# A four-stage attention and feed-forward kernel: every engine's calls written out in one order, and half of the last feed-forward moved into the last ten attention steps

**Trace summary.** One profiled execution on the slowest core, in us unless ns is written; L12 is line 12 of the kernel. 1 busy time (PEld: TensorE's weight loads), 2 busy tenths in 40 slices (PEclk: granted clock), 3 DMA queues, 4 the chain that ended last, 5 costly groups with the idle time before them and its releaser, 6 DMA issues.

```text
span 362.0 us, 6580 instructions
## 1 busy us (share of the span) xinstructions
PE 322.4 (89%) x2256; PEld 283.5 (78%) x2268; DVE 253.1 (70%) x775; ACT 232.9 (64%) x538; POOL 210.6 (58%) x309
## 2 busy tenths in 40 slices
PE   5688889959999999979999989799999999997982
PEld 4566566747889998868989977788999999776872
DVE  1699889886976755867876567777766776464565
ACT  3688876476675778696557878665675665733431
POOL 2579968964755754645695445559657659522000
PEclk9899999999999999999999999999999999999999
DMA  6992340340000000000000000000000000000012
GB/s 177 352 376 70 91 144 0 97 167 2 0 2 2 2 0 2 0 2 0 4 1 2 0 2 0 3 1 2 0 2 3 0 2 1 3 0 0 2 47 70
DMA packets 9873, 14.71 MB, mean 41 GB/s; under 512 B 1136, under 2 KB 7280, under 8 KB 9840
## 3 DMA queue, kind: packets, MB, share of 16 engines
q1 hardware_dynamic: 9312, 13.77, 11.7%
q0 software_dynamic: 528, 0.52, 0.5%
HBM read 12.85 MB, written 1.05 MB: 38 GB/s over the span
## 4 chain that ended last, share of the span: by engine, by line
PE 48%; ACT 22%; DVE 12%; POOL 7%; issue 7%; DMA 3%; SPq 0%; POOLq 0%; DVEq 0%; ACTq 0%
PE pb L1192 30%; ACT sm L629 6%; PE pb L1445 4%; PE pb L1581 4%; ACT pT_hi L635 3%; POOL sm L432 2%; DMA wraw<-in_wo 2%; PE pb L1269 2%; ACT L629 2%; PE pb L1595 2%; DVE umax L928 2%; ACT uqT L614 2%; ACT q_hi L624 2%; POOL xn L366 2%; ACT L604 1%
## 5 line engine op out<-in xcount | busy, mean ns | idle before, releaser
L432 POOL TENSOR_SCALAR sm<-sm,srec,mask_all 128x256 f32<-128x256 f32 x128 | 69.8, 562 | 70.8 <-DVE srec L987 70.7
L629 ACT ACTIVATE sm<-sm,smin 128x256 f32<-128x256 f32 x128 | 63.4, 506 | 0.1
L635 ACT ACTIVATE pT_hi<-pb 128x512 fp32r<-128x512 f32 x64 | 34.6, 594 | 18.9 <-PE pb L1445 18.9
L1192 PE MATMUL pb<-ctx_hi,q_hi 128*128 128x256 f32 x128 | 37.1, 290 | 10.4 <-DVE q_lo L972 10.4
L981 DVE CUSTOM_DVE_ANT_0 sm<-pb,mask_all 128x256 f32<-128x256 f32 x128 | 46.3, 417 | 0.0
L992 DVE TENSOR_TENSOR pT_lo<-pb,pT_hi 128x512 fp32r<-128x512 f32 x64 | 41.1, 683 | 3.6 <-ACT pT_hi L635 3.4
L639 ACT ACTIVATE oT_hi<-pb 128x512 fp32r<-128x512 f32 x32 | 19.1, 596 | 33.7 <-PE pb L1192 33.6
L1192 PE MATMUL pb<-xT_hi,m_hi 128*128 128x256 f32 x128 | 38.7, 302 | 0.0
L1192 PE MATMUL pb<-n_hi,oT_hi 128*128 128x256 f32 x128 | 38.1, 297 | 0.0
L996 DVE TENSOR_TENSOR oT_lo<-pb,oT_hi 128x512 fp32r<-128x512 f32 x32 | 22.0, 688 | 23.0 <-ACT oT_hi L639 22.8
L1192 PEld LDWEIGHTS pb<-ctx_hi,q_hi 128*128 128x128 f32 x128 | 24.0, 187 | 16.9 <-DVE q_lo L972 16.4
(11 more groups left out here) (185 smaller groups left out, 967.0 us busy)
## 6 DMA issues: line engine op xcount, KB each, us to landing
w_raw<-in_w SPq DMA_DIRECT2D x4, 576.0 KB, 5.9
wraw<-in_wgvT SPq DMA_DIRECT2D x4, 512.0 KB, 7.8
xa<-in_x SPq DMA_DIRECT2D x4, 256.0 KB, 7.1
wraw<-in_woutT SPq DMA_DIRECT2D x2, 512.0 KB, 9.8
out<-xb SPq DMA_DIRECT2D x4, 256.0 KB, 2.1
xb<-in_ctxT SPq DMA_DIRECT2D x2, 256.0 KB, 3.1
stage<-in_wk SPq DMA_DIRECT2D x1, 512.0 KB, 9.4
stage<-in_wv SPq DMA_DIRECT2D x1, 512.0 KB, 9.6
```

Source lines behind the costliest of these rows:

```text
L432: g.tensor_scalar(sm[:, n % 2, k, :], sm[:, n % 2, k, :], srec[:, n % 2, k:k + 1], mask_all[:, b, S:S + 1], ALU.mult, ALU.mult).then_inc(n ...
L629: a.activation(sm[:, n % 2, k, :], sm[:, n % 2, k, :], ACT.Exp, bias=smin[:, n % 2, k:k + 1], scale=-1.0, accum_out=ssum[:, n % 2, k:k + 1 ...
L635: a.activation(pT_hi[:, c, :], bank(3 + c), ACT.Copy).then_inc(pT_hi_done, 1)
L1192: last = t_.matmul(dst, a_, b_, start=start and k == 0, stop=stop and k == n - 1, skip_group_check=check)
```

**Starting point.**

| | before |
|---|---|
| time, median of 3 runs | 365.79 us (365.17 to 366.05) |
| profiled execution: time / span | 363.75 us / 362.0 us |
| TensorE matmul busy | 322.4 us (89%) |
| VectorE busy | 253.1 us (70%) |
| ScalarE busy | 232.9 us (64%) |
| GpSimd busy | 210.6 us (58%) |
| instructions | 6,580 |
| mean granted TensorE clock | 0.993 |

**Reference program.**

```python
x = x + _L0_xattn_ref(_layernorm(x), ctx, Wq, bq, Wk, bk)      # 1: attention among 256 context features
x = x + _L0_ffn_ref(_layernorm(x), w_norm, w_gv, w_out)        # 2: ternary-weight gated FFN, 256 -> 2 x 1024 -> 256
x = x + _L1_xattn_ref(_layernorm(x), ctx, mask, Wq, Wk, Wv, Wo)
x = x + _L1_ffn_ref(_layernorm(x), gate_w, up_w, down_w, gate_scale, up_scale, down_scale)
# x: (4, 256, 256), ctx: (4, 256, 128), all float32

# 3: _L1_xattn_ref: 16 heads of 128 in 8 pairs, softmax over 256 keys
q = (text_hidden @ Wq).reshape(B, T_text, N_HEADS, HEAD_DIM).transpose(0, 2, 1, 3)
k = (vision_tokens @ Wk)...; v = (vision_tokens @ Wv)...       # 8 key/value heads, each repeated twice
attn = softmax(where(mask, q @ k.T / scale, -inf))
return (attn @ v) @ Wo

# 4: _L1_ffn_ref: 256 -> 768 -> 256, weights rounded to float8_e4m3fn
gate = jax.nn.silu(_quantized_matmul(x, gate_w, gate_scale))
up = _quantized_matmul(x, up_w, up_scale)
return _quantized_matmul(gate * up, down_w, down_scale)
```

**Patch.** Each engine's work becomes one written-out list of calls from the first to the last, instead of short lists and a loop over the steps. The attention calls are cut in two (two halves of the scores, of the masking, of the exponentials, of the normalising, of the transposes and their splits, of the contexts, of the output projection), and each half has its own place. The PSUM bank of every passing product comes from one table, `PASSING`, in order of use. In the lists the queries of a step come earlier against its scores, and stage 2 of batch 1 begins in step 0 to 1. `fuse`, `f_hi` and `f_lo` hold six chunks; the gate product is copied out of bank 7 by ScalarE and passed through Silu later, in place. Stage 4 of the first 512 rows is put, up to and including the split, between the attention work of steps 22 to 31; its six `down` products follow the attention. The matmuls and their shapes stay as they were; six copies of 128x512 on ScalarE are new.

```diff
-            silu4 = tile(last, "silu4", [P, 2, HALF])
-            fuse = tile(last, "fuse", [P, HALF])
-            f_hi = tile(last, "f_hi", [P, 2, HALF], F32R)
-            f_lo = tile(last, "f_lo", [P, 2, HALF], F32R)
+            f_hi = tile(last, "f_hi", [P, KI, HALF], F32R)
+
+            with ExitStack() as unsplit:
+                fuse = tile(unsplit, "fuse", [P, KI, HALF])
+            f_lo = tile(last, "f_lo", [P, KI, HALF], F32R)
...
-        LEAD = PAIRS + 2
...
-        X4T_BANKS = (7, 7, 7, 4)
...
-        PASSING = [("context", 0), ("context", 1), ("mean", 0), ("kv", 0), ("kv", 1), ("mean", 1), ("kv", 2), ("kv", 3),
...
-        EARLY_PASSING = 9
+
+
+        PASSING = [("context", 0, 3), ("context", 1, 7), ("mean", 0, 3), ("kv", 0, 7), ("kv", 1, 3), ("kv", 2, 7), ("kv", 3, 2),
...
+                   ("out", 7, 7), ("rows", 3, 7), ("rows4", 1, 7), ("gate4", 0, 7), ("gate4", 1, 7), ("gate4", 2, 7),
+                   ("gate4", 3, 7), ("up4", 0, 7), ("up4", 1, 7), ("gate4", 4, 7), ("up4", 2, 7), ("up4", 3, 7), ("up4", 4, 7),
+                   ("gate4", 5, 7), ("up4", 5, 7), ("rows4", 2, 7), ("rows4", 3, 7)]
...
-            for n in range(STEPS):
-                fb, stage_f = divmod(n + LEAD, PAIRS)
-                lb, stage_l = divmod(n, PAIRS)
-                if 1 <= fb < B:
-                    if stage_f == 4:
-                        integers(TB * fb)
-                    if stage_f == 5:
-                        integers(TB * fb + 1)
-                if n + 1 < STEPS:
-                    normalise(n + 1)
-                if stage_l == 4 and lb >= 1:
-                    rows4(lb - 1)
-                if 1 <= fb < B and stage_f == 6:
-                    rows3(fb)
-                if n % 2 == 0:
-                    eighths(n // 2)
-                else:
-                    eighths_out(n // 2)
-            rows4(B - 1)
...
+            normalise(31, 0)
+            eighths_out(14)
+            normalise(31, 1)
+            eighths(15)
+            eighths_out(15)
...
+            def gate4_copy(c):
+                if c == 0:
+                    act.wait_ge(x2_done, NT)
+                    act.wait_ge(ld_scales, 48)
+                act.wait_ge(g4_ps, c + 1)
+                a.activation(fuse[:, c, :], bank(passing_bank("gate4", c)), ACT.Copy).then_inc(g4_done, 1)
+
+            def gate4_silu(c):
+                act.wait_ge(g4_done, c + 1)
+                a.activation(fuse[:, c, :], fuse[:, c, :], ACT.Silu, scale=gsc4[:, c:c + 1]).then_inc(silu4_done, 1)
+
+            def gate4(c):
+                act.wait_ge(g4_ps, c + 1)
+                act.wait_ge(down_ps, c - KI + 1)
+                a.activation(fuse[:, c - KI, :], bank(c % 2), ACT.Silu, scale=gsc4[:, c - KI:c - KI + 1]).then_inc(silu4_done, 1)
+
+            def fuse_high(c):
+                act.wait_ge(fuse_done, c + 1)
+                a.activation(f_hi[:, c % KI, :], fuse[:, c % KI, :], ACT.Copy).then_inc(f_hi_done, 1)
...
+            queries(27)
+            gate4_silu(0)
+            gate4_silu(1)
+            probs(25, 0)
+            gate4_silu(2)
+            probs(25, 1)
+            outputs(24)
             fuse_high(0)
...
+            def fused(c):
+                if c == 0:
+                    dve.wait_ge(ld_scales, 48)
+                dve.wait_ge(silu4_done, c + 1)
+                dve.wait_ge(u4_ps, c + 1)
+                i = c % KI
+                up = bank(passing_bank("up4", c) if c < KI else (2, 7)[c % 2])
+                v.scalar_tensor_tensor(fuse[:, i, :], up, usc4[:, i:i + 1], fuse[:, i, :], ALU.mult, ALU.mult).then_inc(fuse_done, 1)
+
+            def fuse_low(c):
+                dve.wait_ge(f_hi_done, c + 1)
+                v.tensor_tensor(f_lo[:, c % KI, :], fuse[:, c % KI, :], as_f32(f_hi[:, c % KI, :]), ALU.subtract).then_inc(f_lo_done, 1)
...
+            probs_low(31, 0)
+            probs_low(31, 1)
+            fuse_low(3)
+            outputs_low(31)
+            fuse_low(4)
+            added3(3)
+            stats4(3)
+            fuse_low(5)
+            rows4_low(2)
+            rows4_low(3)
+            fused(6)
+            output(0, 0)
+            fused(7)
+            fuse_low(6)
+            fuse_low(7)
+            output(0, 1)
+            fused(8)
+            fused(9)
+            fused(10)
+            fuse_low(8)
+            fuse_low(9)
+            fused(11)
+            fuse_low(10)
+            fuse_low(11)
             output(1, 0)
...
-            def scores(n):
+            def scores(n, h):
                 b = n // PAIRS
                 keys = slice(b * S, (b + 1) * S)
                 pe.wait_ge(q_lo_done, n + 1)
-                if n == 0:
+                if n == 0 and h == 1:
                     left, count = left_bank(last_passing(2))
                     pe.wait_ge(left, count)
                 if n >= 1:
-                    pe.wait_ge(sm_done, 4 * n)
-                for h in range(2):
-                    for t in range(TB):
-                        rows = slice(h * TOK + t * P, h * TOK + (t + 1) * P)
-                        last = product(bank(1 + h)[:, t * S:(t + 1) * S],
-                                       [(q_hi[:, rows], q_lo[:, rows], ctx_hi[:, keys], ctx_lo[:, keys])])
-                    last.then_inc(s_ps, 1)
-
-            def probs4(n):
+                    pe.wait_ge(sm_done, 4 * (n - 1) + 2 * h + 2)
+                for t in range(TB):
+                    rows = slice(h * TOK + t * P, h * TOK + (t + 1) * P)
+                    last = product(bank(1 + h)[:, t * S:(t + 1) * S],
+                                   [(q_hi[:, rows], q_lo[:, rows], ctx_hi[:, keys], ctx_lo[:, keys])])
+                last.then_inc(s_ps, 1)
...
+            def wide4(weight, c, dst):
                 h, i = divmod(c, KI)
-                pe.wait_ge(x4T_lo_done, 2 * (h + 1))
+                tok = slice(h * HALF, (h + 1) * HALF)
+                n = 0
+                for k in range(KD):
+                    for part in (xT_hi, xT_lo):
+                        last = t_.matmul(dst, weight[:, k, i * P:(i + 1) * P], part[:, k, tok], start=n == 0, stop=n == 2 * KD - 1)
+                        n += 1
+                return last
+
+            def gate4(c):
+                pe.wait_ge(x4T_lo_done, 2 * (c // KI + 1))
                 if c == 0:
                     pe.wait_ge(w8_done, GATE_UP_PIECES)
-                    pe.wait_ge(q_lo_done, STEPS)
-                    pe.wait_ge(sm_done, 4 * STEPS)
-                if c == 1:
-                    pe.wait_ge(x4T_lo_done, B - 1)
-                tok = slice(h * HALF, (h + 1) * HALF)
-                for weight, dst, free, done in ((gate8, bank(c % 2), silu4_done, g4_ps), (up8, bank((2, 7)[c % 2]), fuse_done, u4_ps)):
-                    if c >= 2:
-                        pe.wait_ge(free, c - 1)
-                    n = 0
-                    for k in range(KD):
-                        for part in (xT_hi, xT_lo):
-                            last = t_.matmul(dst, weight[:, k, i * P:(i + 1) * P], part[:, k, tok], start=n == 0, stop=n == 2 * KD - 1)
-                            n += 1
-                    last.then_inc(done, 1)
+                if c < KI:
+                    at = passing("gate4", c)
+                else:
+                    at = c % 2
+                    if c < KI + 2:
+                        pe.wait_ge(q_lo_done, STEPS)
+                        pe.wait_ge(sm_done, 4 * STEPS)
+                    else:
+                        pe.wait_ge(silu4_done, c - 1)
+                wide4(gate8, c, bank(at)).then_inc(g4_ps, 1)
+
+            def up4(c):
+                if c < KI:
+                    at = passing("up4", c)
+                else:
+                    at = (2, 7)[c % 2]
+                    if c == KI:
+                        pe.wait_ge(sm_done, 4 * STEPS)
+                    if c == KI + 1:
+                        left, count = left_bank(last_passing(7))
+                        pe.wait_ge(left, count)
+                    if c >= KI + 2:
+                        pe.wait_ge(fuse_done, c - 1)
+                wide4(up8, c, bank(at)).then_inc(u4_ps, 1)
...
-            for n in range(STEPS):
-                fb, stage_f = divmod(n + LEAD, PAIRS)
-                feeding = 1 <= fb < B
-                late = feeding and fb >= 2
-                j = TB * fb
-                lb, stage_l = divmod(n, PAIRS)
-                if n + 2 < STEPS:
-                    queries(n + 2)
-                if late and stage_f == 0:
-                    gate_half(j, 0)
...
-            gate_up(2)
-            attn_out(STEPS - 1)
-            gate_up(3)
-            for c in range(4, 2 * KI + 4):
-                down(c - 4)
-                if c == 4:
-                    rows4(B - 1)
-                if c < 2 * KI:
-                    gate_up(c)
...
+            rows3(0)
+            queries(0)
+            fuse_qk(6)
+            value_half(2, 0)
+            scores(0, 0)
+            scores(0, 1)
```

(251 more changed lines are left out.)

1434 lines of the change are left out of this document (993 added, 441 removed).

**Predicted.** The prediction took TensorE to bound the kernel, with only 39.6 us idle to win. It took 6 + 2.5 + 2 = 10.5 us off 365.8, so about 355.5 us, range 348 to 364.

**After the run.** The edit saved 4.4% of the run time.

The kernel after takes 348.83 us (median, 348.06 to 350.40), the kernel before in the same comparison 365.92 us (365.17 to 367.47): a ratio of 0.9557, 95% interval 0.9513 to 0.9600. The profiled execution took 348.66 us with a span of 346.8 us, against 363.75 and 362.0 us before.

The account below looks back on a forecast made before the run.

Parts of the forecast that it names:

- What bounds the kernel: Whole span: TensorE's matmuls, unchanged, are busy for 322.4 of 362.0 us; an order can win only the idle 39.6 us.
- The attention steps: Attention stretch: queries issued earlier against scores hide the split, and cut calls let other work stand in; 6 us off.
- The end: End of the kernel: six buffers let chunks overlap in fuse, high and low part, half done in attention steps; 2.5 us off.
- one step: Between 300 and 345 us: only six down products cover the last layer norm, so 3.0 us idle stay roughly.
- The second half of the reason: End: half the chunks are done in the attention steps, where ScalarE and VectorE, about 70% busy, have room; within 2.5 us.
- The first 80 us: Start: TensorE idles 17.5 us, much of it at the start and behind loads that keep their order; 2 us off.
- The other side: Last ten attention steps: fixed lists and bank 7 stall TensorE 1.2 us each, 12 us in all, ending near 367.3; slower 0.09.

**Why the prediction was right, and its terms too small.**

**What bounds the kernel.** The prediction said that TensorE bounds it and that an order can only win TensorE's idle time, 39.6 us. That held: busy time stayed at 322.4 and 322.3 us, and idle time fell by 15.1 us to 24.5 us, which is all but 0.1 us of the difference of the spans, 362.0 to 346.8 us. The median went from 365.92 to 348.83 us, a ratio of 0.9557 (0.9513 to 0.9600). Forecast were 355.5 us, range 348 to 364: the direction was right, the time lies at the low edge, and the sum of 10.5 us was too small by a third against the 15.2 us of the two traces, by more against the 17.1 us of the medians. (365.8 less 10.5 is 355.3, which the prediction rounds to 355.5.) That the time still fell inside the range, 0.8 us above its lower bound, owes something to luck: two terms were too small, and one too large.

**The attention steps: predicted 6 us, measured 9.2 us.** The main cause of the measured gain lies here: TensorE's waits for `q_lo`, the low part of the queries, went from 8.5 us to none, and with them most of the 9.2 us. The prediction said that queries issued earlier on TensorE would hide the split into high and low part. It named the right wait and missed what made the split late, so its 6 us were a guess below the 8.5 us. Most of the idle time sat in steps that also carry stage 2, where ScalarE has a Silu, with a table load on either side of it, and four exponentials in its list ahead of the queries. ScalarE in the kernel before, around one of four such places (start us, us, engine, line, operation; the reads of accumulators are left out), and below it the TensorE row whose wait it caused:

```profile
153.52 1.28 ACT L604 ACT_TABLE_LOAD   x1
154.82 1.15 ACT L604 ACTIVATE su<-su,gsc 128x1024 f32<-128x1024 f32 x1
155.88 1.23 ACT L608 ACTIVATE su<-su,plus_round,uqs 128x1024 f32<-128x1024 f32 x1
157.01 1.06 ACT L635 ACTIVATE pT_hi<-pb 128x512 fp32r<-128x512 f32 x2
158.09 1.28 ACT L629 ACT_TABLE_LOAD   x1
159.38 0.51 ACT L629 ACTIVATE sm<-sm,smin 128x256 f32<-128x256 f32 x1
...
161.36 0.57 ACT L624 ACTIVATE q_hi<-pb 128x512 fp32r<-128x512 f32 x1
```
```profile
162.72 0.38 PE L1192 MATMUL pb<-ctx_hi,q_hi 128*128 128x256 f32 x1 [2.13 <-DVE q_lo L972]
```

ScalarE's copy of the queries comes 7.8 us after the first table load, behind a Silu, a rounding, two copies, a second table load and four exponentials, and TensorE stands for 2.13 us. With these four Silus replaced by a Copy of the same shape (the gate of two batches is then not passed through Silu), and every call left in its place, the kernel before took 357.77 instead of 364.75 us, and TensorE's idle time between 80 and 300 us fell from 11.35 to 3.2 us, the waits for `q_lo` from 8.5 to 0.8 us. That shows where the time was lost. The kernel after keeps all four Silus and has four more table loads, 16 against 12, but in all four places ScalarE takes the queries between the Silu and the second table load. TensorE's list also gives them more room: at the place shown the scores start 4.3 us behind the end of the query product (150.9 to 155.2 us), and those of the next step 8.1 us behind theirs (157.6 to 165.7 us), where the kernel before has 3.5 us between the two, its stop left out. ScalarE in the kernel after, at one of the four places:

```profile
149.31 1.28 ACT L704 ACT_TABLE_LOAD   x1
150.60 1.15 ACT L704 ACTIVATE su<-su,gsc 128x1024 f32<-128x1024 f32 x1
151.66 0.58 ACT L724 ACTIVATE q_hi<-pb 128x512 fp32r<-128x512 f32 x1
152.26 1.28 ACT L729 ACT_TABLE_LOAD   x1
```

That the written-out order absorbs this delay is read from its trace; no run puts the queries alone back in it, so which of its places does it stays open. Three simple edits of the loop could not do it. Queries one place earlier on all engines took away the waits for `q_lo` (0.7 us left) and made the kernel 9.2 us slower; queries first on ScalarE and VectorE alone, 14.8 us slower; scores ahead of the contexts, 11.8 us slower. Each uncovered another wait: the first for two operands of stage 2 and of the layer norm (3.7 and 4.3 us), the second for the normalised probabilities (15.0 us), the third for stage 2's calls again (7.1, 5.5 and 5.0 us). And with the two halves of every attention call of the kernel after joined it took 365.22 us, as much as the kernel before. The earlier queries that the prediction relied on removed the wait by themselves but not the time; only together with the cut calls and their places did they pay here.

**The end: predicted 2.5 us, measured 5.35 us.** The reason was right in part: six buffers let the fuse, high and low parts of neighbouring chunks overlap. TensorE's 2.8 us of waits for the low part of a chunk are gone, close to the 2.5 us taken off for them. What was missed is one step, which said that the idle 3.0 us between 300 and 345 us would stay because only six `down` products cover the last layer norm. They cover it: TensorE waits 0.5 us there in the kernel after. In the kernel before, the transposes of that norm stood right behind the first `down` product, and TensorE waited 2.7 us; one chunk later it did not. The second half of the reason, that stage 4's first half gains by standing in the attention steps, was not borne out. With the buffers, the overlap and the later transposes alone the kernel before took 359.04 instead of 364.63 us, with 5.3 us of idle time behind 300 us, as in the kernel after. The kernel after with the move undone took 350.30 us, 1.5 us more, in an interval that overlaps its own. The steps that received the work, 240 to 300 us, had 0.6 us of idle TensorE time to give before: there was next to nothing to fill.

**The first 80 us: predicted 2 us, measured 0.5 us.** Idle time there is 17.05 instead of 17.5 us. The order changed much in this stretch, but TensorE's waits changed names rather than length: 4.2 us for the first weights stay (4.1 before); 2.9 us for normalised rows (`xn`) are new, and those for the probabilities of stage 1 (`pr`) rose from 0.9 to 2.8 us; 2.9 us for stage 1's `qk` and 2.7 us for the first probabilities of stage 3 (`sm`) are gone.

**The other side.** The case against it was that bank 7 and the fixed lists would hold TensorE for about 1.2 us in each of the last ten steps. Between 240 and 300 us TensorE was busy for 59.97 of 60 us; the six extra copies and the grouped Silus of stage 4 did not make it stand.

**What to carry to other kernels.**

Look at which steps of a loop hold the idle time before asking which wait it has: here the steps without foreign work ran at 6.5 us without a stall, and the idle time sat beside four activations with another table. In a loop that keeps TensorE 95% busy, the place of a call covers one wait and uncovers another, so moving a single call is a gamble (three edits, 9 to 15 us slower), while an order that places all calls, cut in halves, at once took 9.2 us of idle time out of the attention. A move into a stretch pays only what idle time that stretch has; one row of busy time tells that beforehand (59.40 of 60 us here). The dull edit (more buffers, next chunk first, one transpose later) was worth 5.6 us alone and 7.7 and 5.4 us in two other orders.

**What the runs showed of the hardware.**

A stop of TensorE can cost more than its length. With the queries one place earlier, TensorE's idle time grew by 1.6 us, by the gaps between its matmuls, and the span by 11.3 us; the other 9.7 us are longer matmul time for the same matmuls. Part of that is the granted clock. That kernel, around and after a stop for the row transposes (stretch, then busy us and instructions of TensorE, its weight loads, VectorE, ScalarE and GpSimd; the third last figure of a line is the granted clock):

```profile
184.20:187.20 3.00, 0.98 (x9) 0.98 (x10) 1.99 (x6) 2.95 (x11) 2.81 (x5) 1.00 0.01 3
187.20:190.60 3.40, 3.40 (x15) 3.01 (x14) 0.69 (x1) 0.32 (x1) 3.32 (x7) 0.51 0.00 0
190.60:194.00 3.40, 3.40 (x28) 3.31 (x27) 2.07 (x9) 0.60 (x1) 1.89 (x3) 0.99 0.00 0
```

TensorE stood for 2.04 us, worked again for 1.0 us, and then the clock was at half, 1.2 instead of 2.4 GHz, for 3.4 us, in which products of 256 columns started 0.21 us apart, against 0.12 us behind it. By our estimate such a stretch costs half its length, about 1.7 us, and four of them 6.8 of the 9.7 us. The kernel has four of them behind 75 us, the kernel before none between 75 and 360 us; there it stops for 2.13 us twice and 2.7 us twice without one, so the drop does not follow every stop. The Trainium skill, in "TensorE: Matmul & The Clock Gate", section "HAM oscillation — how this bites in real kernels", tells of waits after which the engine's next work starts at the low clock; this trace agrees, by the clock of 0.51 behind the stop, though here the first 1.0 us of the next work still ran at the full clock.

The table loads are as dear as their rows: 1.28 us each, and in the rows above the second load starts 0.02 us after the end of the copies ahead of it (158.07 us), and the Silu 0.02 us after the end of the first load. The Trainium skill, in "ScalarE: Activation LUTs", section "What ACT_TABLE_LOAD costs", gives about 1.28 us for the load and about 1.38 us for a drain with it, 2.66 us for a switch. The load agrees; the drain does not show in the rows here, where there are 0.02 us on either side, and taking eight loads away lowered ScalarE's busy time by 10.2 us (232.9 to 222.7), which is eight times 1.28 us. The measurement decides.
